# Cross-attention with a mixture of experts: queries of all batches made early from a turned input, and layer-norm sums on ScalarE

**Profile.** How to read it: one execution, slowest core, us unless ns; L and a number is a source line. 1 busy time by engine, 2 the same in 40 slices (tenths; PEclk the granted TensorE clock), 3 DMA queues, 4 the chain that set the end, 5 groups by cost and what they waited for, 6 DMA issues and landing times.

```text
span 806.7 us, 14068 instructions
## 1 busy us (share of the span) xinstructions
PE 748.7 (93%) x4512; PEld 612.7 (76%) x4512; DVE 629.3 (78%) x1827; ACT 464.8 (58%) x778; POOL 524.8 (65%) x585
## 2 busy tenths in 40 slices
PE   5457798899999999999999999999999999999998
PEld 4345676677887878788787878888887878787887
DVE  2877688698979889798979798897989797883221
ACT  3455475566657575666666575766666665655221
POOL 1767676767767767867687677768676777673100
PEclk9888998999999999999999999999999999999999
DMA  9310020101020001201020100201020101101010
GB/s 272 119 21 14 1 61 15 67 14 55 17 56 30 30 37 20 68 27 53 18 71 14 66 15 9 67 28 53 19 70 27 54 16 20 42 14 66 2 66 13
DMA packets 41050, 34.81 MB, mean 43 GB/s; under 512 B 23409, under 2 KB 38926, under 8 KB 38926
## 3 DMA queue, kind: packets, MB, share of 16 engines
q1 hardware_dynamic: 39713, 33.45, 13.7%
q10 hardware_dynamic: 1261, 0.44, 0.3%
HBM read 28.30 MB, written 4.33 MB: 40 GB/s over the span
## 4 chain that ended last, share of the span: by engine, by line
DVE 43%; POOL 23%; issue 16%; PE 14%; ACT 3%; DVEq 1%; DMA 0%; POOLq 0%; ACTq 0%
POOL over L346 15%; DVE fsum L1632 9%; DVE top L1625 7%; PE y_ps L1164 6%; DVE fold_a L1646 5%; PE h_ps L1151 5%; DVE g L1799 3%; POOL roots L414 3%; POOL attn L346 2%; DVE lean L1641 2%; DVE fsum L1672 2%; ACT over L612 2%; DVE fold_b L1652 1%; DVE unsettled L1703 1%; DVE f_stats L1597 1%
## 5 line engine op out<-in xcount | busy, mean ns | idle before, releaser
L346 POOL TENSOR_TENSOR over<-S,tau 128x1232 f32<-128x1232 f32 x128 | 286.8, 2256 | 109.1 <-DVE tau L1668 106.3
L1164 PE MATMUL y_ps<-w_sb,hid 128*128 128x256 f32 x1152 | 284.7, 383 | 3.6 <-ACT hid L670 2.7
L1151 PE MATMUL h_ps<-x1nT,w_sb 128*128 128x256 f32 x1152 | 286.9, 386 | 0.3 <-DVE g L1799 0.3
L1164 PEld LDWEIGHTS y_ps<-w_sb,hid 128*128 128x128 f32 x1152 | 212.8, 191 | 37.9 <-issue 7.7
L1151 PEld LDWEIGHTS h_ps<-x1nT,w_sb 128*128 128x128 f32 x1152 | 214.0, 192 | 30.4 <-issue 2.6
L610 ACT ACTIVATE signs<-over 128x1232 bf16<-128x1232 f32 x96 | 118.2, 1233 | 71.7 <-POOL over L346 71.1
L1799 DVE SCALAR_TENSOR_TENSOR g<-h_ps,sw_all 128x512 f32<-128x512 f32 x128 | 86.5, 684 | 78.9 <-ACT hid L670 44.2
L1632 DVE TENSOR_REDUCE fsum<-over 128x16 f32<-128x1232 f32 x96 | 137.2, 1429 | 13.7 <-POOL over L346 11.2
L670 ACT ACTIVATE hid<-g 128x512 f32<-128x512 f32 x144 | 89.5, 624 | 83.1 <-PE y_ps L1164 56.0
L346 POOL TENSOR_TENSOR attn<-S,tau 128x1232 f32<-128x1232 f32 x32 | 71.4, 2252 | 42.8 <-DVE tau L1679 42.8
L1625 DVE MAX8 top<-S 128x8 f32<-128x77 f32 x512 | 74.5, 221 | 6.7 <-ACT S L600 6.7
(11 more groups left out here) (106 smaller groups left out, 922.8 us busy)
## 6 DMA issues: line engine op xcount, KB each, us to landing
sw_all<-sw_scratch SPq DMA_DIRECT2D x16, 1024.0 KB, 4.7
x_sb<-in_x SPq DMA_DIRECT2D x16, 256.0 KB, 2.8
w_sb<-in_w SPq DMA_DIRECT2D x2, 2048.0 KB, 12.7
out_y<-wk_sb SPq DMA_DIRECT2D x16, 256.0 KB, 2.1
sw_all<-in_ctx SPq DMA_DIRECT2D x1, 1078.0 KB
v_block<-v_all SPq DMA_DIRECT2D x56, 9.6 KB
wk_sb<-in_wk SPq DMA_DIRECT2D x1, 256.0 KB, 4.4
wq_sb<-in_wq SPq DMA_DIRECT2D x1, 256.0 KB, 4.4
```

Of the source, the lines that this page charges most:

```text
L346: return pool.tensor_tensor(dst, S[:, p, t, :, 0:NK], tau[:, p, t].rearrange("p (h o) -> p h o", o=1).broadcast_to([P, NH, NK]), ALU.subtract)
L1151: last = pe.matmul(h_ps[:, i % 2, c, :], w1_sb[:, e, k, c * P:(c + 1) * P], x1nT[:, p, k, :], start=(k == 0), stop=(k == KC - 1))
L1164: last = pe.matmul(y_ps[:, t, :], hid[:, i % 2, c, t * P:(t + 1) * P], w2_sb[:, e, c, :], start=(i == 0 and t == 0 and c == 0), stop=(i == ...
```

**Starting point.**

| | before |
|---|---|
| time, median of 3 (range) | 809.01 us (808.73 to 810.06) |
| span of the profiled execution | 806.7 us |
| PE busy | 748.7 us (93%) |
| PEld busy | 612.7 us (76%) |
| DVE busy | 629.3 us (78%) |
| ACT busy | 464.8 us (58%) |
| POOL busy | 524.8 us (65%) |
| share of the chain that ended last | DVE 43%, POOL 23%, issue 16%, PE 14%, ACT 3% |

**Task.**

```python
def _layernorm(x, axis=-1, eps=1e-05):
    m = jnp.mean(x, axis=axis, keepdims=True)
    v = jnp.var(x, axis=axis, keepdims=True)
    return (x - m) / jnp.sqrt(v + eps)

# attention: 16 heads of 16, x + attention(layernorm(x), ctx)
qh = _split_heads(q @ Wq + bq)
kh = _split_heads(k @ Wk + bk)
vh = _split_heads(v @ Wv + bv)
attn = sparsemax(jnp.einsum('bhqd,bhkd->bhqk', qh, kh) * HEAD_DIM ** -0.5)
out = jnp.einsum('bhqk,bhkd->bhqd', attn, vh)
out = out.transpose(0, 2, 1, 3).reshape(B, L, D_MODEL) @ Wo + bo

# feed-forward: x + ffn(layernorm(x)); 8 experts, the top 2 of a row weighted, and one shared
logits = jnp.einsum('btd,ed->bte', x, gate_w)
hidden = jnp.square(jax.nn.relu(jnp.einsum('nd,ehd->neh', xf, w1)))
expert_out = jnp.einsum('neh,edh->ned', hidden, w2)
moe_out = jnp.einsum('ned,ne->nd', expert_out, we).reshape(Bx, Tx, Dx)
sh = jnp.square(jax.nn.relu(jnp.einsum('btd,hd->bth', x, cfc)))
return moe_out + jnp.einsum('bth,dh->btd', sh, cproj)
```

**Change tried.**

- Queries. The mean of Wq over its rows is subtracted from Wq once, so x need not be centred. A turned copy of x comes from outside as a new input. The raw product (x times centred Wq) of all batches is made in the fill: batches 0 and 1 go straight on, six are held in SBUF, and eight are stored to DRAM and loaded back one a turn.
- The bias is multiplied by the root of a row's variance, and the scale of the norm is applied where the scores are copied out of PSUM. For batches 2 to 15 the roots go to DRAM and come back spread over all partitions, and VectorE adds root times bias to the raw queries; for batches 0 and 1 TensorE adds it from a diagonal matrix.
- Row statistics of both norms: ScalarE sums a row and then the squares about the mean, each with an accumulating activation, instead of VectorE's batch-norm operations. GpSimd adds the epsilon.
- The sequences of pieces on all engines are rearranged, in the fill and in `turn`, and the loads are put in another order and split.

```diff
 # TensorE
-            def new_turned(b, t):
-                pe.wait_ge(xn_ready.sem, xn_ready.at(b, t + 1))
...
                 for k in range(KC):
-                    last = pe.transpose(m_ps[:, t, k * P:(k + 1) * P], xn[:, t, k * P:(k + 1) * P], ident[:])
-                last.then_inc(xT_done.sem, 1)
-
-            def new_queries(b, c):
...
+            def raw_queries(j, c):
+                if j == 0:
+                    pe.wait_ge(q_taken.sem, q_taken.at(0))
+                pe.wait_ge(xT_loaded[raw_slot(j)], raw_loads(j))
+                pe.wait_ge(raw_taken.sem, raw_taken.at(j - (2 if j < TWO_BANKS else 1)))
+                if j == 1:
+                    pe.wait_ge(s_taken.sem, s_taken.at(0))
+                for k in range(KC):
+                    last = pe.matmul(raw_bank(j)[:, c * TOK:(c + 1) * TOK], wq_sb[:, k, c * P:(c + 1) * P],
+                                     xT_slots[raw_slot(j)][:, k, :], start=(k == 0), stop=(k == KC - 1))
+                if c:
+                    last.then_inc(raw_done.sem, 1)
...
 # ScalarE
-            def new_norm(b, p):
...
-                    act.activation(xn[:, t], x_sb[:, p, t], ACT.Identity, bias=ln_shift[:, t:t + 1],
-                                   scale=ln_rstd[:, t:t + 1]).then_inc(xn_ready.sem, 1)
+            def row_sums(b, src, spare, total, minus, chain):
+
+                for t in range(T):
+                    act.activation(spare[:, t], src[:, t], ACT.Identity, accum_out=total[:, t:t + 1]).then_inc(chain.sem, 1)
+                act.wait_ge(chain.sem, chain.at(b, T))
+                act.activation(minus[:], total[:], ACT.Copy, scale=-1.0 / D).then_inc(chain.sem, 1)
+
+            def row_squares(b, src, spare, minus, square, chain, ready):
+
+                act.wait_ge(chain.sem, chain.at(b))
+                for t in range(T):
+                    act.activation(spare[:, t], src[:, t], ACT.Square, bias=minus[:, t:t + 1],
+                                   accum_out=square[:, t:t + 1]).then_inc(ready.sem, 1)
...
-            def new_turned(b, t):
-                act.wait_ge(q_done.sem, q_done.at(b - 1))
-                act.wait_ge(xT_done.sem, xT_done.at(b, t + 1))
-                act.activation(xnT[:, :, t * P:(t + 1) * P], pair(t), ACT.Copy).then_inc(xT_taken.sem, 1)
-
-            def new_queries(b):
+            def take_raw(j):
+                home = staged[j] if j < SPILLED else q_raw[:, RAW[j] - DIRECT]
+                act.wait_ge(raw_done.sem, raw_done.at(j))
+                act.activation(home, raw_bank(j).rearrange("p (k n) -> p k n", k=KC), ACT.Copy).then_inc(raw_taken.sem, 1)
...
 # VectorE
-            def norm_stats(b, t, src, stats, mv, minus, veps, chain, ready):
-
-                dve.bn_stats(stats[:, t], src).then_inc(chain.sem, 1)
-                dve.wait_ge(chain.sem, chain.at(b, 2 * t + 1))
-                dve.bn_aggr(mv[:, t], stats[:, t]).then_inc(chain.sem, 1)
-                dve.wait_ge(chain.sem, chain.at(b, 2 * t + 2))
-                dve.tensor_scalar(minus[:, t:t + 1], mv[:, t, 0:1], -1.0, None, ALU.mult)
-                dve.tensor_scalar(veps[:, t:t + 1], mv[:, t, 1:2], LN_EPS, None, ALU.add).then_inc(ready.sem, 1)
...
+            def new_queries(b):
...
+                for c in range(KC):
+                    dve.scalar_tensor_tensor(qT[:, c].rearrange("a (t p) -> a t p", t=T), roots_by_tile, bq_sb[:, c:c + 1],
+                                             q_raw[:, (b - DIRECT) % HELD, c].rearrange("a (t p) -> a t p", t=T),
+                                             ALU.mult, ALU.add).then_inc(q_taken.sem, 1)
...
 # the repeating turn of TensorE
                 if old:
                     layer2(b - 3, 5, 0)
-                if new:
-                    new_turned(b, 1)
-                if old:
                     layer2(b - 3, 5, 1)
                     layer2(b - 3, 6, 0)
-                    layer2(b - 3, 6, 1)
-                if new:
-                    new_queries(b, 0)
-                    new_queries(b, 1)
-                if late:
-                    layer1(b - 2, p, 0, 0)
                 if new:
                     new_scores(b, 0)
```

More of the change, by code:

```diff
@@ L48 @@
 LN_EPS = 1e-5
+DIRECT = 2
+HELD = 6
+RAW = tuple(range(DIRECT + HELD, 16)) + tuple(range(DIRECT, DIRECT + HELD))
+SPILLED = len(RAW) - HELD
+TURNED = 4
+TWO_BANKS = 8
 class Signal:
@@ L111, in xattn_moe_kernel @@
         v_block = sb("v_block", [P, RING, len(BLOCKS), 2 * DH])
[L112 to L116, removed]
+        ln_sum, ln_minus, ln_square, ln_veps = (sb(f"ln_{n}", [P, T]) for n in ("sum", "minus", "square", "veps"))
+        unread = sb("unread", [P, T, D], BF16)
+        ln_rstd, ln_root = sb("ln_rstd", [P, 2, T]), sb("ln_root", [P, 2, T])
+        root_all = sb("root_all", [P, TOK])
+        q_raw = sb("q_raw", [P, HELD, KC, TOK])
         qT = sb("qT", [P, KC, TOK])
@@ L158, in xattn_moe_kernel @@
         y = wk_sb
+        xT_slots = (x1nT[:, 0], x1nT[:, 1], g[:, 0], g[:, 1], hid[:, 1])
+        staged = [attnT[:, 2 * i:2 * i + 2] for i in range(CHUNKS // 2)]
+        staged += [spare_over[:, lo:lo + KC * TOK].rearrange("p (k n) -> p k n", k=KC)
+                   for lo in range(2 * D + P, FLAT * T - KC * TOK + 1, KC * TOK)]
         s_ps = ps("s_ps", [P, SB, BANK])
@@ L213, in x_loads, with raw_slot, raw_bank, raw_loads @@
             return 8 * b + 16
+        def raw_slot(j):
+            return 2 + j % TURNED if j % TURNED < TURNED - 1 else 0
+        def raw_bank(j):
+            return s_ps[:, 1] if j % 2 and j < TWO_BANKS else m_ps[:, 1]
+        def raw_loads(j):
+            return 16 * (j // TURNED + (1 if j % TURNED < TURNED - 1 else 2))
         def rt(r, t):
@@ L294, in _ @@
+            sp.wait_ge(consts, N_CONSTS)
+            for j in range(TURNED - 1):
+                load_turned(j)
             sp.dma_start(x_sb[:, 1], x[1].rearrange("(t p) d -> p t d", p=P)).then_inc(x_loaded[1], 16)
-            sp.dma_start(ctx_sb[:, 2:], ctx_in[2:].rearrange("b k d -> k b d")).then_inc(more_loaded, 16)
+            load_direct(1)
             sp.dma_start(wo_sb[:], chunked(wo)).then_inc(o_loaded, 16)
-            sp.dma_start(w1_sb[:, 0:E], w1.rearrange("e (k p) n -> p e k n", p=P)).then_inc(w_ffn, 16)
+            load_turned(3)
@@ L298, in _ @@
+            sp.dma_start(w1_sb[:, 0:4], w1[0:4].rearrange("e (k p) n -> p e k n", p=P)).then_inc(w_ffn, 16)
+            load_turned(4)
+            store_raw(0)
+            load_turned(5)
+            store_raw(1)
+            sp.dma_start(w1_sb[:, 4:E], w1[4:].rearrange("e (k p) n -> p e k n", p=P)).then_inc(w_ffn, 16)
+            load_turned(6)
+            store_raw(2)
+            load_turned(7)
+            store_raw(3)
             sp.dma_start(w1_sb[:, E], chunked(cfc)).then_inc(w_ffn, 16)
-            sp.dma_start(w2_sb[:, 0:E], w2.rearrange("e (k p) n -> p e k n", p=P)).then_inc(w_ffn, 16)
@@ L300, in _ @@
             sp.dma_start(w2_sb[:, E], chunked(cproj)).then_inc(w_ffn, 16)
             sp.dma_start(gate_sb[:], chunked(gate_w)).then_inc(w_ffn, 16)
-            sp.wait_ge(consts, N_CONSTS)
+            load_turned(8)
+            store_raw(4)
+            load_turned(9)
+            store_raw(5)
+            sp.dma_start(w2_sb[:, 0:4], w2[0:4].rearrange("e (k p) n -> p e k n", p=P)).then_inc(w_ffn, 16)
+            load_turned(10)
+            store_raw(6)
+            load_turned(11)
+            store_raw(7)
@@ L350, in subtract @@
             def subtract(b, p, r, t):
+                if b == 1 and r == 0:
+                    pool.wait_ge(q_stored, 16 * SPILLED)
                 if r:
@@ L540, in _ @@
             act.dma_start(head_of[:], head_of_in).then_inc(head_loaded, 16)
-            act.dma_start(bq_sb[:], bq).then_inc(q_loaded, 16)
+            act.dma_start(bq_sb[:], bq).then_inc(bq_loaded, 16)
+            act.dma_start(bq_rows, row(bq_row, P)).then_inc(bq_loaded, 16)
             act.dma_start(bv_sb[:], row(bv, NK)).then_inc(v_loaded, 16)
@@ L694, in fill @@
[L694 to L697, removed]
+                new_squares(1, 1)
+                take_raw(2)
+                sign_or_relu(0, 0, 1, 0)
+                take_raw(3)
+                pair_keys(2)
+                take_raw(4)
+                sign_or_relu(0, 0, 1, 1)
+                pair_context(3)
+                take_raw(5)
+                take_raw(6)
+                take_raw(7)
@@ L698, in fill @@
+                sign_or_relu(0, 0, 2, 0)
+                take_raw(8)
+                sign_or_relu(0, 0, 2, 1)
+                pair_keys(3)
+                pair_context(4)
+                direct_queries(1, 0)
+                direct_queries(1, 1)
                 new_scores(1, 1, 0)
+                pair_keys(4)
+                sign_or_relu(0, 0, 3, 0)
                 pair_context(5)
-                sign_or_relu(0, 0, 3, 0)
+                new_scores(1, 1, 1)
                 sign_or_relu(0, 0, 3, 1)
-                new_scores(1, 1, 1)
@@ L923, in turn @@
```

(82 more changed lines are left out.)

898 lines of the change are left out of this document (476 added, 422 removed).

**Predicted.** The prediction took TensorE to bound the repeating turns. From 809 us it subtracted 34 us of TensorE work and added 5 us for the fill, giving 780 us, expected between 764 and 798.

**Outcome.** The edit cost 2.2% of the run time.

The changed kernel took 826.13 us, median of 4 runs (824.02 to 826.95), against 809.53 us for the kernel before beside it (808.73 to 810.14): ratio 1.022, 95% interval 1.0189 to 1.0252. It is slower, and above the range forecast. The profiled execution took 826.84 us by its time and 825.0 us by its span.

The account below looks back on a forecast made before the run.

Parts of the forecast that it names:

- the step that failed first: Repeating turns: TensorE bounds them, so work taken off it shortens the end; 2.8 us a turn, about 12 batches, 34 us.
- strongest way to the other side: Turns: Newton rounds, not TensorE, hold the length; longer ScalarE statistics plus a crowded fill add some 8 us, giving 817 us.
- two small adds: VectorE in the turns: it gains two small adds a batch while losing four statistics groups; no size given for the adds.
- the forecast had 2.8: Each turn: 2.8 us less TensorE work, from x's turns (0.81 us a batch) and moved query matmuls (2.01 us a batch).
- charged 3 to 6 us: Fill: some 28 us more matmuls against 37 us idle TensorE; copies and batch 0's latency chain cost 3 to 6 us.
- the forecast had 4: ScalarE in the turns: eight row sums gained, scalings and copies lost, an estimated 4 us more a turn, which it can carry.
- the VectorE statistics: VectorE: four statistics groups a batch go, 418 ns each for the first operation alone.

**Why the prediction was wrong.**

**The turns are not bound by TensorE.** This was the step that failed first: TensorE was busy 394.7 of 400 us, so every microsecond taken off it was counted as time, 34 us in all. With 26.8 us of expert products left out of the old kernel, 2.7 us in each of ten turns, its time stayed at a ratio of 1.000 (0.9977 to 1.0022) and the turn at 44.6 us. What holds the turn is the Newton loop: GpSimd's pass over the scores, ScalarE's signs and VectorE's sums, the new tau, and the next pass. TensorE had so much other work that it filled almost all of the loop's time, but less of it shortened nothing. When the loop was made 0.2 us shorter, the turn became 0.2 us shorter; when work on VectorE made it 1.0 us longer, the turn became 1.0 us longer. The page of before held the hint: the chain that ended last lay for 43% on VectorE, 23% on GpSimd and only 14% on TensorE. The forecast read the busy share and left the chain aside. Its own "strongest way to the other side", that the Newton rounds hold the turn, was what happened, with other reasons for the loss.

**The main cause of the loss is the adds of root times bias to the raw queries.** The forecast called them "two small adds" and gave them no price. Beside an idle GpSimd one takes 0.48 us, some 13.5 us for 28. They took 46.8 us, 1.71 us each, because an add that reads two operands from SBUF is held until GpSimd's running pass ends, and GpSimd is in a pass of 2.25 us a half most of the time just there. They stand inside the last round of the loop, ahead of the sums that the next tau needs, so that this round, from the start of the pass to the end of tau, goes from 7.64 to 8.66 us. Put alone into the old kernel, at the same places and with an unused output, they take it to a ratio of 1.0204 (1.0184 to 1.0224); the whole change measured 1.022 (1.0189 to 1.0252). That the two totals are so close is in part chance: with the adds alone 8.0 us are lost between batches 5 and 13, in the changed kernel 2.8, and it loses 5.8 us ahead of batch 0's check and 2.1 behind the last.

One turn round by round shows why, in us, from the start of one pair of GpSimd's passes to the start of the next; the last line runs from the passes that write the attention to the next batch's first. "Reductions" is the changed kernel with each add replaced by a reduction that does not wait:

| | before | changed | adds alone in the old kernel | reductions, batch 5 | reductions, batch 7 | reductions, batch 12 |
|---|---|---|---|---|---|---|
| first round | 10.5 | 10.6 | 10.5 | 10.7 | 12.5 | 12.5 |
| second | 10.3 | 9.3 | 10.3 | 9.3 | 9.3 | 9.3 |
| third | 9.4 | 9.8 | 9.4 | 9.8 | 9.8 | 11.3 |
| last | 7.7 | 8.7 | 8.7 | 7.7 | 7.7 | 8.1 |
| to the next batch | 6.7 | 6.6 | 6.7 | 6.6 | 6.6 | 6.6 |
| turn | 44.6 | 45.0 | 45.6 | 44.0 | 45.9 | 47.8 |

The adds make the last round 1.0 us longer in both kernels that have them, and without their wait it is back at 7.7 us. In the changed kernel this is 1.1 and 1.6 us in the turns of batches 4 and 5 and 1.0 in each from 6 to 14, 11.9 us together. The other rounds are together 0.6 us shorter than before. So the change without the wait gained 0.6 us in the one turn that shows it, batch 5's at full clock, where the forecast had 2.8; with the wait a turn loses 0.4.

**How much of the loss is shown inside the changed kernel.** With the reductions, batches 2 to 5 took 180.0 us, against 186.6 with the adds and 179.7 in the old kernel. Not all of these 6.6 us are the adds' own wait: 3.3 of them lie in the first round of batch 4's turn, 13.8 us with the adds and 10.5 with the reductions, where an operation of the check for convergence was held by GpSimd's pass for 2.21 us. After batch 5 the test breaks down, in two steps. First, at a granted clock of 1.00 up to 412 us, the first round grows from 10.7 to 12.5 us: now an operation of the check and a fold of the signs begin within GpSimd's passes, and take 2.23 and 1.89 us instead of 0.15 and 0.49. Then TensorE waits in one piece of about 2 us in each turn, its granted clock falls to half for 6.8 us, the third round grows from 9.8 to 11.3 us, and the kernel takes 846.4 us. With the adds on ScalarE (842.15 us), and with a square moved ahead (849.37 us), it went the same way. With the adds on ScalarE and the second norm's statistics back on VectorE (829.97 us), turns of 44.6 us stand beside turns of 46.6 from batch 7 on, and the long ones are those in which the fold is held. That these holds make the first round longer is read from the traces; no run took them out. What a whole run would take with none of them and at full clock stays open.

**The fill took in the matmuls, but not for nothing.** The forecast put them into idle time of TensorE and charged 3 to 6 us. TensorE's busy time in the first 100 us did go from 62.6 to 79.6, at a granted clock of 0.97 instead of 0.88, and batch 1's check came 4.4 us late. That size came out right, but no run took the fill apart, so it may be luck. It is not the adds: batch 0's check is 5.8 us late before the first of them runs, and with the reductions it is 5.2 us late.

**ScalarE carried the row sums.** It went from 255.4 to 266.2 busy us of 400, some 1.2 us a turn where the forecast had 4, and the VectorE statistics, some 57 us over the run, were gone. The first norm's were worth nothing: they stood behind the last tau, in a stretch that GpSimd's 13 us of work held at 17.2 us both before and after. The second norm's stood in the loop, and are the 0.6 us: with the adds on ScalarE, putting them back on VectorE made the second round 1.2 us longer (10.5 instead of 9.3) and the third 0.6 shorter (9.1 instead of 9.8). The third is shorter then because GpSimd need not wait for ScalarE's sum of squares, about 2 us in each turn of the changed kernel from 234 us on:

```profile
504.65 0.19 POOL L497 TENSOR_SCALAR f_veps<-f_square 128x2 f32<-128x2 f32 x1 [1.98 <-ACT wv_sb L655]
```

**What to carry to other kernels.**

An engine that is busy for nearly 99% of its time can still be filling the time of another's loop: before work is taken off it, follow the chain of waits around one repeating turn, and price the change only where it meets that chain. Price a VectorE instruction by where its operands lie and by what GpSimd does at that moment, not by its size; a reduction, or an operand in PSUM, can take the place of an add that would wait. Then look which instruction stands beside GpSimd's pass next: here the wait moved on to a check and a fold. When a kernel is relieved on TensorE, look at its granted clock afterwards, turn by turn.

**What the runs showed of the hardware.**

A VectorE `TENSOR_TENSOR` or `SCALAR_TENSOR_TENSOR` with two tensors in SBUF that began within GpSimd's pass was held to its end, whatever its own size (each of the two kernels has one exception, a fold early in the fill that took 0.48 us beside a pass of 2.9 us instead of 2.25). The 128x256 add went from 0.48 to as much as 2.47 us, a bf16 fold of 128x640 from 0.47 to as much as 2.47, and an operation of two columns from 0.15 to 2.21 us. That last one (`below`), VectorE in the changed kernel:

```profile
212.43 0.16 DVE L1912 SCALAR_TENSOR_TENSOR unsettled<-asum,tol_sum 128x2 f32<-128x2 f32 x1 [1.13 <-ACT attn L748]
212.50 2.21 DVE L1913 SCALAR_TENSOR_TENSOR below<-asum,tol_sum 128x2 f32<-128x2 f32 x1
```

and GpSimd in the same stretch:

```profile
212.43 2.27 POOL L433 TENSOR_TENSOR over<-S,tau 128x1232 f32<-128x1232 f32 x1
```

Two kinds with one input in SBUF did not wait: the reduction took 682 to 701 ns in all 28 places, and a gate of 128x512 with one operand in PSUM took 0.69 us within a pass. The Trainium skill states both in "SBUF — State Buffer", section "Who interferes with whom": an instruction of VectorE with two SBUF inputs contends with one of GpSimd that reads SBUF, and a reduction does not. The numbers here agree.

One tensor in SBUF was not enough in every case. Of the two scalings of a 128x128 tile by one column in the fill of the changed kernel, the one that began before the pass took 0.28 us and the one that began within it 2.30. VectorE, both together:

```profile
36.24 2.49 DVE L1800 TENSOR_SCALAR over<-ident,ln_root 128x128 f32<-128x128 f32 x2
```

and GpSimd, both halves:

```profile
36.40 4.46 POOL L433 TENSOR_TENSOR over<-S,tau 128x1232 f32<-128x1232 f32 x2 [0.56 <-DVE tau L1877]
```

GpSimd pays a little too: its pair of passes took 4.64 us beside the adds and 4.46 us without them.

The granted clock does not follow TensorE's busy share alone. With 381.0 of 400 us busy (95%) it stayed at 1.00 in the relieved old kernel, and with 376.0 of 400 (94%) it was 0.99 in the changed one; with 188.7 of 200 us (94%) and one wait of about 2 us in every turn, in the changed kernel with the reductions, it was 0.94: half of it for 6.8 us of each turn, that is 1.2 instead of 2.4 GHz. At half clock four matmuls took 1.91 us, at full clock 1.03.
